# ScalarE takes the leaky step of layer 1 ahead of the last square of the preceding group

**Profile.** The page is one execution under the profiler, slowest core; times in us unless marked ns, Lnnn a source line. Parts: engine busy times, 40 slices in busy tenths (PEclk is TensorE's granted clock), DMA queues, the critical chain, the costliest instruction groups (busy, mean ns, idle before and its releaser), DMA issues.

```text
span 185.9 us, 4532 instructions
## 1 busy us (share of the span) xinstructions
PE 167.2 (90%) x1009; PEld 125.7 (68%) x1009; DVE 159.4 (86%) x976; ACT 159.2 (86%) x588; POOL 140.7 (76%) x238
## 2 busy tenths in 40 slices
PE   2959899999999999999999999999999999999400
PEld 1335667887777777778777778777777777787200
DVE  1484579999999999999999999999999999877780
ACT  2255699999999999999999999999999999988621
POOL 4233566589888888888888888898888888974633
PEclk9987999999999999999999999999999999999955
DMA  3899867778878657666666666777735111222113
GB/s 101 198 218 210 216 184 203 199 187 228 228 217 228 185 161 204 195 180 179 175 188 185 173 192 190 196 197 202 199 114 150 39 45 55 89 80 63 56 56 113
DMA packets 70075, 30.12 MB, mean 162 GB/s; under 512 B 20000, under 2 KB 70048, under 8 KB 70048
## 3 DMA queue, kind: packets, MB, share of 16 engines
q1 hardware_dynamic: 68480, 29.31, 58.3%
q10 hardware_dynamic: 1568, 0.53, 1.3%
HBM read 21.43 MB, written 8.39 MB: 160 GB/s over the span
## 4 chain that ended last, share of the span: by engine, by line
PE 71%; POOL 11%; issue 6%; ACT 4%; DVE 3%; DMA 2%; SPq 1%; POOLq 0%; DVEq 0%; ACTq 0%
PE y_ps L615 14%; PE sx_ps L603 13%; PE y_ps L610 13%; PE z_ps L631 12%; PE z_ps L625 12%; POOL o L243 5%; POOL u L235 3%; PE pt_ps L593 3%; PE z_ps L620 3%; DMA adj<-in_adj 2%; ACT sq_junk L517 1%; POOL prob L216 1%; ACT y L503 1%; ACT pT L490 1%; POOL score L229 1%
## 5 line engine op out<-in xcount | busy, mean ns | idle before, releaser
L243 POOL TENSOR_SCALAR o<-r,rstd,nmr 128x128 f32<-128x128 f32 x96 | 41.8, 449 | 8.6 <-DVE nmr L348 8.6
L603 PEld LDWEIGHTS sx_ps<-pT,x 128*128 128x128 f32 x256 | 33.7, 193 | 15.9 <-issue 13.4
L235 POOL TENSOR_TENSOR u<-x,b_bc 128x512 f32<-128x512 f32 x32 | 40.8, 1273 | 0.0
L356 DVE SCALAR_TENSOR_TENSOR z_ps<-z_ps,rstd,g_bc 128x128 f32<-128x128 f32 x128 | 36.2, 351 | 0.2
L517 ACT ACTIVATE sq_junk<-z_ps 128x128 f32<-128x128 f32 x128 | 33.7, 277 | 2.9 <-PE z_ps L631 1.7
L615 PE MATMUL y_ps<-y,W_sb 128*128 128x512 f32 x64 | 35.9, 643 | 0.2
L631 PEld LDWEIGHTS z_ps<-W3c,y 128*128 128x128 f32 x256 | 32.5, 191 | 4.7 <-ACT y L509 1.6
L289 DVE CUSTOM_DVE_ANT_0 e_junk<-xe,own_ps 128x128 f32<-128x128 f32 x128 | 34.5, 277 | 1.0 <-PE own_ps L581 0.9
L631 PE MATMUL z_ps<-W3c,y 128*128 128x128 f32 x256 | 33.9, 275 | 1.5 <-ACT y L509 1.5
L603 PE MATMUL sx_ps<-pT,x 128*128 128x128 f32 x256 | 34.2, 277 | 0.5 <-ACT pT L490 0.5
L223 POOL TENSOR_TENSOR score<-adj,e_lk 128x256 f32<-128x256 f32 x32 | 19.6, 612 | 19.0 <-ACT e_lk L483 14.4
(11 more groups left out here) (64 smaller groups left out, 228.5 us busy)
## 6 DMA issues: line engine op xcount, KB each, us to landing
x<-in_x SPq DMA_DIRECT2D x32, 256.0 KB, 3.1
out<-o SPq DMA_DIRECT2D x32, 256.0 KB, 3.2
xe<-in_x SPq DMA_DIRECT2D x63, 128.0 KB, 3.4
adj<-in_adj SPq DMA_DIRECT2D x64, 64.0 KB, 2.8
W_sb<-in_L_gnn_W ACTq DMA_DIRECT2D x3, 64.0 KB, 3.5
xe<-in_x ACTq DMA_DIRECT2D x1, 128.0 KB, 2.8
W_sb<-in_L_gnn_W SPq DMA_DIRECT2D x1, 64.0 KB, 2.0
b_bc<-in_L_gnn_b ACTq DMA_DIRECT2D x1, 64.0 KB, 4.3
```

The costliest lines, as they stand in the source:

```text
L235: pool.tensor_tensor(u[g % 4][:, :, :], xt[g % RING][:, :, :], each_tile(b_bc), ALU.add).then_inc(u_made, 1)
L243: last = pool.tensor_scalar(o[g % RING][:, s, :], r[g % RING][:, s, :], rstd[(g + 1) % RING][:, 1, s:s + 1], nmr[g % RING][:, s:s + 1], op ...
L356: last = V.scalar_tensor_tensor(z_ps[g % 3][:, s, :], z_ps[g % 3][:, s, :], rstd[g % RING][:, 0, s:s + 1], g_bc[:, :], op0=ALU.mult, op1=A ...
L603: last = T.matmul(sx_ps[:, s * P:(s + 1) * P], xt[g % RING][:, s, :], pT[g % 2][:, s, :, :].rearrange("p t i -> p (t i)"), start=True, sto ...
```

**Timings so far.**

- median of 3 runs: 187.28 us (187.18 to 187.84)
- the profiled execution, its own time: 187.73 us
- its span in the profile: 185.9 us
- busy share: PE, VectorE, ScalarE, GpSimd: 90%, 86%, 86%, 76%
- chain that ended last: PE 71%, GpSimd 11%, issue 6%, ScalarE 4%
- one group in steady state (20 to 172 us): 4.94 us
- one square with its sum, start to start: 0.25 us
- granted TensorE clock, 20 to 160 us: 1.00 of full speed

**Computes.**

```python
Wh = h @ W
Whc = Wh.reshape(B, C, k, Fd)                                   # k = 64, Fd = 128
e = leaky(jnp.squeeze(Whc @ a, -1), 0.2)
scores = jax.nn.softmax(blocks * e[..., :, None], axis=-1)      # diagonal blocks of adj
out = jnp.einsum('bcij,bcjf->bcif', scores, Whc)
y = leaky(out @ W1 + b1, 0.01)
y = leaky(y @ W2 + b2, 0.01)
z = y @ W3 + b3 + out
z = (z - mean(z)) / sqrt(var(z) + 1e-5) * ln_g + ln_b
return layernorm(x + z)                                         # x is (8, 2048, 128), float32
```

**Patch.**

`squares` takes the tiles that it is to do. The loop calls it twice: for the first three tiles ahead of `hidden_1(n)`, and for the fourth behind it. The second call repeats two waits that were met long before. The semaphore that tells the squares' end is raised by the fourth square as it was.

```diff
-            def squares(g):
+            def squares(g, tiles):
                 if real(g):
                     wait(act, z_done, g)
                     wait(act, moments_copied, g - 2)
-                    for s in range(TG):
+                    for s in tiles:
                         last = S.activation(sq_junk[:, s, :], z_ps[g % 3][:, s, :], ACT.Square, scale=F ** -0.5,
                                             accum_out=moments[g % 2][:, 0, s, 1:2])
-                    last.then_inc(var1_made, 1)
+                    if s == TG - 1:
+                        last.then_inc(var1_made, 1)
...
                 leaky_e(n + 3)
-                squares(n - 1)
+                squares(n - 1, range(TG - 1))
                 hidden_1(n)
+                squares(n - 1, range(TG - 1, TG))
                 prob_copy(n + 1)
                 logs(n - 1)
                 root(n - 1)
```

**Effect.** The kernel now needs 0.8% more time.

| | before | changed |
|---|---|---|
| median | 187.14 us (15 runs) | 188.86 us (15 runs) |
| ratio to before | | 1.008, 95% interval 1.0061 to 1.0099 |
| span of the profiled execution | 185.9 us | 187.3 us |
| one group in steady state (mean of 18) | 4.935 us | 4.980 us |

The change made the kernel 0.8% slower. The loss is even: 0.045 us a group over 30 groups is 1.4 us, which is the difference of the two spans (the medians differ by 1.7 us).

The account below looks back on a forecast made before the run. The prediction took a TensorE and ScalarE ring repeating every 4.94 us as the bound. Of 0.10 us per group, 0.06 to 0.09 us is kept; 30 groups at 0.07 us save 2.1 us, giving 185.2 us, range 184.0 to 187.3 us.

Parts of the forecast that it names:

- Layer 2's product would stop waiting: On TensorE, layer 2's hidden product waits for ScalarE's layer-1 leaky step behind the fourth square; about 0.10 us per group.
- The leaky step would start 0.15 us earlier: On ScalarE, layer 1's leaky step starts at 96.99 us instead of 97.14 us, which covers the 0.10 us.
- The copies, logarithm and root would start 0.10 us later: On ScalarE, the moved square comes back behind the leaky step, delaying these by 0.10 us; root at 98.93 us.
- The next step could start 0.12 us after the root: On ScalarE, with nothing else holding it, layer 2's leaky step starts at 99.05 us, 0.02 us earlier than before.
- Layer 2's leaky step has 0.07 us of slack: Its end lies 0.37 us ahead of its product, layer 1's 0.30 us; so 0.07 us of lateness costs nothing.
- VectorE would follow: VectorE, idle 0.18 us a group waiting for the root, should follow the faster group.
- The way to the other side: 0.10 us of idleness on ScalarE, short steps' gaps unshrunk: 5.03 us a group, 190 us; chance of slower 0.1.

**Why the prediction was wrong.**

The forecast was 185.2 us, faster by 1%; the kernel took 188.86 us, slower by 0.8%. The main cause of the loss: with one square behind it, layer 1's leaky step stands ready 0.10 us before TensorE has its product, and that idle time lies on the way that then binds: from z's end over layer 1's product and ScalarE's leaky step, fourth square, copies, logarithm and root to layer 2's leaky step, and from there over TensorE's product back to the next z. That way grew by 0.09 us, 0.05 us of it was slack, and 0.045 us a group is left, 1.4 us over 30 groups. Runs that lengthen and shorten this way bear it out: with two squares behind the leaky step, where the wait is 0.35 us, a group took 5.24 us instead of 4.98 (196.3 us); with one square behind it and only that square's sum and its read-out, 0.09 us, left out it took 4.89 us (186.1 us), and with the whole fourth square left out 4.83 us (184.3 us), where TensorE's own work stops it.

Step by step:

- **Layer 2's product would stop waiting: right.** The 0.10 us are gone from it: its product takes 1.02 us, as layer 1's does, instead of 1.13 us.
- **The leaky step would start 0.15 us earlier: right.** It starts 0.86 us after the group's first square instead of 1.02 us, and the wait in front of it is the 0.10 us that was forecast.
- **The copies, logarithm and root would start 0.10 us later: right.** The root stands 2.81 us behind the first square, against 2.71 us before.
- **The next step could start 0.12 us after the root: wrong, and this is the step that failed.** Layer 2's leaky step starts 0.23 us after the root (99.60 to 99.83 us), much as before (98.83 to 99.07 us), though TensorE had ended its product at 99.58 us and so no longer held it. With two squares behind layer 1's leaky step, where that product was over 0.51 us before, the gap was 0.23 us as well. With 0.12 us the leaky step of layer 2 would have come 0.02 us earlier than before; it came 0.09 us later. These 0.11 us times 30 are 3.3 us, nearly all of the distance from 185.2 us to the result.
- **Layer 2's leaky step has 0.07 us of slack: nearly right.** It was 0.05 us: from this step to the next group's first square it took 1.99 us before and takes 1.94 us where it binds.
- **VectorE would follow: right.** It waits 0.22 us for the root, in place of 0.18 us, and is not on the chain.

Why the gap was misread: before the change, TensorE ended layer 2's product at 99.02 us, the root ended at 99.04 us (98.83 + 0.21), and the leaky step started at 99.07 us. Both could have been what released it; the forecast took the product, and so counted 0.11 us as ScalarE's to give back. The 0.12 us came from a root followed by another operation (the last tile's normalising) near the end. The trace before held the case that decides it, a short step of ScalarE (another one, not the root), this very leaky step behind it, and TensorE long done. ScalarE and TensorE of the kernel before, early:

```profile
19.55 0.20 ACT L483 ACTIVATE e_lk<-e_x 128x4 f32<-128x4 f32 x1 [1.09 <-DVE e_x L289]
19.78 0.69 ACT L509 ACTIVATE y<-y_ps,b_sb 128x512 f32<-128x512 f32 x1
```

```profile
17.80 1.02 PE L615 MATMUL y_ps<-y,W_sb 128*128 128x512 f32 x2
```

The product was over at 18.82 us, nearly a microsecond before, and still the step took 0.23 us to follow. Read from there, layer 2's leaky step would have come 0.10 us later, less 0.05 to 0.07 us of slack: 0.03 to 0.05 us a group slower, or 188.2 to 188.8 us from the 187.28 us of before. The way to the other side that the prediction named, gaps of the short steps that don't shrink, is what came, at half of its price of 0.09 us a group, a price that left out the slack counted elsewhere in the same forecast: the gap behind the root stayed, and only the gap ahead of the squares, which waits for z, shrank from 0.23 to 0.19 us.

The rival that the later copies of the probabilities delay the attention product and so the group is out: with the copies put ahead of the fourth square the wait of that product's weight load fell by 0.25 us a group, the product no longer lost the 0.04 us that it had lost, and the kernel still took 189.1 us. Two runs that moved the root behind layer 2's leaky step, meant to take the root out of that way, settled nothing: they took 190.6 and 191.3 us, because the later root closed another loop of waits, through 3.79 us of VectorE's work.

One thing stays open. With the copies ahead of the fourth square the leaky step did follow the root after 0.12 us:

```profile
100.05 0.21 ACT L534 ACTIVATE y<-lnv 128x8 f32<-128x8 f32 x1
100.17 0.67 ACT L509 ACTIVATE y<-y_ps,b_sb 128x512 f32<-128x512 f32 x1
```

It gained nothing, since there the square started 0.40 us after the second copy and the logarithm 0.23 us after the read-out. What decides whether two neighbours overlap was not isolated.

**To carry to other kernels.**

Before counting a gap as slack, find out which of the candidates released the step: where two of them end within 0.05 us of each other (here a root at 99.04 us and a product at 99.02 us), look for the same pair of instructions at a place where one candidate is long done. Moving a step ahead of another pays only up to the moment its input is there; past that the move buys idle time, and beyond that way's slack it costs in full if the engine is on the second-longest way. So follow that second way through to its end, in durations of start to start, before the move, and note how little it is behind (here 0.05 of 4.94 us).

**What was not expected of the hardware.**

- Neighbouring ScalarE steps do not all overlap. Layer 2's leaky step to the normalising behind it: 0.58 to 0.59 us from start to start for a step of 0.69 us, so 0.10 us of overlap. The Trainium skill, "ScalarE: Activation LUTs", section "What ACT_TABLE_LOAD costs", says that back-to-back ACTIVATEs overlap by about 93 ns; that pair agrees. The root of 0.21 us and the leaky step behind it did not overlap in the changed kernel: 0.23 us from start to start, with TensorE's product over 0.25 us before. The same held for the second copy of the probabilities (0.38 us) and the logarithm behind it: 0.40 us. For these pairs the trace differs from that sentence, and the measured gap is what counts.
- The read-out of a square's sum is worth 0.09 us on ScalarE: without it the group was 0.088 us shorter.
